# Position bias built inside the causal stage, and V products over 128 rows

### What is the reference?

```python
# x: [64 sequences, 128 positions, 128 features]; ctx: [64, 77, 128]; 16 heads of 8
x = x + self_attention(layernorm(x))                      # softmax(q k / sqrt(8)) v, biases
x = x + cross_attention(layernorm(x), ctx)                # 77 keys a sequence, biases
x = x + expert_choice_ffn(layernorm(x))                   # 16 experts, gated
x = x + causal_attention_with_rope(layernorm(x))
q, k, v = layernorm(x) @ wq, ctx @ wk, ctx @ wv           # the last cross attention
bias = rel_bias[buckets(mem - tgt)]                       # [16 heads, 128 targets, 77 keys]
x = x + softmax(q k + bias) v @ wo
x = x + token_choice_ffn(layernorm(x))                    # 8 experts, 2 each
```

### What was edited?

The work of relative_bias moves into attention. The two small matmuls, the copy of the line and turn64 come ahead of the loop; the line is stored in slot 20; the 30 window loads follow two to a slot from slot 22; the activation that makes bias stands in slot 50, and biasT is made in 18 pieces of 512 columns in slots 50 to 67. The V products of every stage take all 128 rows of v_ones and probs. In the first three cross groups of each attention, rows 64 to 127 of a v_ones buffer are multiplied by a column that is 1 up to key 77 and 0 behind it, before the new V is written.

```diff
@@ -70,7 +70,7 @@
     return ap[:, bass.ds(b, 1), :].rearrange("p b n -> p (b n)")
 
 
-def attention(nc, c, stages, ahead, *, x_dram, ctx_dram, scratch):
+def attention(nc, c, stages, ahead, *, x_dram, ctx_dram, scratch, lines):
 
 
 
@@ -152,6 +152,19 @@
         both_bias = sb("both_bias", [P, len(stages), D], F32) if biased_any else None
         masked = sb("masked", [P, 2, P], BF16) if causal_any else None
 
+        rel = next((st for st in stages if st.rel), None)
+        if rel:
+            span = P + S_CTX - 1
+            rel.w["bias"] = sb("bias", [P, 4, 4 * S_CTX], BF16)
+            rel.w["biasT"] = sb("biasT", [P, 2, 3, 4 * P], F16)
+            rel.w["turn64"] = sb("turn64", [P, 32], F16)
+            line = sb("line", [H, 2, span], F32)
+            wide = sb("wide", [P, 2, 2, 4, S_CTX], F32)
+            wideT = sb("wideT", [P, 2, 3, 4, P], F32)
+        line_made, line_copied, line_stored = sem("line_made"), sem("line_copied"), sem("line_stored")
+        windows_in, windowsT_in = sem("windows_in"), sem("windowsT_in")
+        bias_done, biasT_high, biasT_low, turn64_done = (sem(x) for x in ("bias_done", "biasT_high", "biasT_low", "turn64_done"))
+
         ring = a.ps(f"{name}_ps_ring", [P, 3, 2, 512])
         ps_o = a.ps(f"{name}_ps_o", [P, 512])
         ps_a = a.ps(f"{name}_ps_a", [P, 512])
@@ -177,6 +190,7 @@
         v_done = sem("v_done")
         ones_done = sem("ones_done")
         cleared = sem("cleared")
+        cut_done = sem("cut_done")
         masked_done = sem("masked_done")
         s_made, max_done = sem("s_made"), sem("max_done")
         turn_made, turn_done = sem("turn_made"), sem("turn_done")
@@ -213,6 +227,26 @@
                     for n, rows in enumerate((slice(0, 2 * GB), slice(2 * GB, 6 * GB), slice(6 * GB, B))):
                         sp.dma_start(c.x[:, rows, :], x_dram[:, rows, :]).then_inc(x_in[n], 16)
 
+                def windows():
+
+                    window = lambda u, odd, first, n: bass.AP(lines.tensor, (2 * u + odd) * 4 * 2 * span + first,
+                                                              [[1, n], [2 * span, 4], [1, S_CTX]])
+                    for u in range(2):
+                        yield wide[:, u, 0], window(u, 0, 0, P), windows_in
+                        yield wide[64:P, u, 1], window(u, 1, 0, 64), windows_in
+                        yield wide[0:64, u, 1], window(u, 1, 64, 64), windows_in
+
+                    windowT = lambda half, jj, u: bass.AP(
+                        lines.tensor, (2 * half + jj) * 4 * 2 * span + span + 32 * (2 - u) - (96 - S_CTX), [[1, 32], [2 * span, 4], [1, P]])
+                    for jj in range(2):
+                        for part in range(2):
+                            rows = slice(64 * jj + 32 * part, 64 * jj + 32 * part + 32)
+                            for half in range(2):
+                                for u in range(3):
+                                    yield wideT[rows, half, u], windowT(half, jj, u), windowsT_in
+
+                to_load = windows() if rel else iter(())
+
                 def load_ctx(q):
 
                     cols = GB * S_CTX
@@ -285,6 +319,14 @@
                         sp.dma_start(outT[:, q % 2, 1, :],
                                      bass.AP(rden_dram.tensor, rden_dram[q % 2].offset, [[GB * P, H], [0, HD], [1, GB * P]])
                                      ).then_inc(outT_in[q % 2], 16)
+                    if rel and s == 20:
+                        sp.wait_ge(line_copied, 1)
+                        sp.dma_start(lines, line[:]).then_inc(line_stored, 16)
+                    if rel and s >= 22:
+                        if s == 22:
+                            sp.wait_ge(line_stored, 16)
+                        for tile, src, landed in (w for w in (next(to_load, None), next(to_load, None)) if w):
+                            sp.dma_start(tile, src).then_inc(landed, 16)
                     if s == 24:
                         for tile, src in ahead:
                             sp.dma_start(tile, src).then_inc(ahead_in, 16)
@@ -389,6 +431,11 @@
                             nc.scalar.activation(raw[:, q % 2, :, r * P:(r + 1) * P], ps_o[:].rearrange("p (j t) -> p j t", j=4),
                                                  ACT.Copy).then_inc(raw_done, 1)
 
+                    if rel and s == 50:
+                        act.wait_ge(windows_in, 96)
+                        nc.scalar.activation(rel.w["bias"][:].rearrange("p (u j) n -> p u j n", j=2),
+                                             wide[:].rearrange("p u j g n -> p u j (g n)"), ACT.Copy).then_inc(bias_done, 1)
+
                     if (q := group_at(s, T_AT - 1)) is not None and of(q).causal:
 
                         act.wait_ge(shift_done, nth_causal(q))
@@ -430,6 +477,11 @@
                             act.wait_ge(ones_done, 2)
                         if q >= 3:
                             act.wait_ge(pv_made, 8 * (q - 2))
+                        if of(q).cross and nth_cross(q) <= 3:
+
+                            old = v_ones[64:P, q % 3].rearrange("p b h v -> p (b h v)")
+                            nc.scalar.activation(old, old, ACT.Copy, scale=of(q).w["live"][64:P, 0:1]).then_inc(cut_done, 1)
+                            act.wait_ge(cut_done, nth_cross(q))
                         v_out = v_ones[0:nk, q % 3, :, :, 0:VW:4].rearrange("p b h v -> p (b h) v")
                         nc.scalar.activation(v_out, ps_a[0:nk, :].rearrange("p (b v) -> p b v", v=HD), ACT.Copy).then_inc(v_done, 1)
 
@@ -456,6 +508,13 @@
                         if n == len(stages) - 1:
                             ins.then_inc(both_done, 1)
 
+                if rel:
+                    for v in range(4):
+                        rows = slice(32 * v, 32 * v + 32)
+                        nc.vector.tensor_copy(rel.w["turn64"][rows, :], c.turn[rows, P - 32 - 32 * v:P - 32 * v]).then_inc(turn64_done, 1)
+                    dve.wait_ge(line_made, 2)
+                    nc.vector.tensor_copy(line[:], ps_a[0:H, 0:2 * span].rearrange("p (w n) -> p w n", w=2)).then_inc(line_copied, 1)
+
                 for s in range(last + 1):
                     n = s - S_AT - 1
                     if 0 <= n < PAIRS and n % 2 == 1:
@@ -526,6 +585,19 @@
                                 x_ready(dve, q)
                             nc.vector.bn_stats(stats[:, q % 2, r, :], c.x[:, GB * (q % NG) + r, :]).then_inc(stats_done, 1)
 
+                    if rel and 50 <= s < 68:
+                        k = s - 50
+                        half, u = divmod(k % 6, 3)
+                        full, out = wideT[:, half, u].rearrange("p g n -> p (g n)"), rel.w["biasT"][:, half, u, :]
+                        if k < 6:
+                            if k == 0:
+                                dve.wait_ge(windowsT_in, 16 * 24)
+                            nc.vector.tensor_copy(out, full).then_inc(biasT_high, 1)
+                        else:
+                            low = slice(32, 64) if k < 12 else slice(96, P)
+                            dve.wait_ge(biasT_high, k % 6 + 1)
+                            nc.vector.tensor_tensor(out[low], full[low], out[low], ALU.subtract).then_inc(biasT_low, 1)
+
                     if (q := group_at(s, 34)) is not None:
 
                         dve.wait_ge(sums_in[q % 2], nth(q))
@@ -538,6 +610,11 @@
                     if st.biased:
                         mm(ps_a[:, n * D:(n + 1) * D], st.w["bv"][:, 0:1].to_broadcast([P, P]), st.w["wo"][:], start=True, stop=True
                            ).then_inc(bo_made, 1)
+
+                if rel:
+                    for way in range(2):
+                        mm(ps_a[0:H, way * span:(way + 1) * span], rel.w["rel_bias"][:], rel.w["buckets"][:, way * span:(way + 1) * span],
+                           start=True, stop=True).then_inc(line_made, 1)
 
                 def ring_free(u):
 
@@ -612,6 +689,11 @@
                                        masked[at, jj, 32 * u:P].rearrange("p (g t) -> p g t", g=1).to_broadcast([32, 4, free]),
                                        start=True, stop=False, skip_group_check=True)
                         if st.rel:
+                            if n % (8 * NG) == 0:
+                                pe.wait_ge(bias_done, 1)
+                                pe.wait_ge(biasT_high, 6)
+                                pe.wait_ge(biasT_low, 12)
+                                pe.wait_ge(turn64_done, 4)
                             for u in range(4):
                                 for jj in range(2):
                                     v = (3 - u + 2 * jj) % 4
@@ -657,8 +739,8 @@
                         for jj in range(2):
                             for g in range(4):
                                 j = 2 * half + jj
-                                ins = mm(ps_o[32 * g:32 * g + VW, j * P:(j + 1) * P], v_ones[0:nk, q % 3, r, 4 * j + g, :],
```

(25 more changed lines are left out.)

### What does the profiler show before the change?

How to read it: one execution, slowest core, us unless ns; L and a number is a source line. 1 busy time by engine, 2 the same in 40 slices (tenths; PEclk the granted TensorE clock), 3 DMA queues, 4 the chain that set the end, 5 groups by cost and what they waited for, 6 DMA issues and landing times. The chain is left out here.

```text
span 2292.9 us, 71573 instructions
## 1 busy us (share of the span) xinstructions
PE 1776.5 (77%) x29614; PEld 1176.7 (51%) x29614; DVE 1340.9 (58%) x2806; ACT 1165.5 (51%) x1640; POOL 1167.5 (51%) x1049
## 2 busy tenths in 40 slices
PE   4888889999967937877777418999989999994544
PEld 2555556666656834544554204555555555553533
DVE  2777764555466776866655235777765444433762
ACT  2777775767623424544444104666766666641132
POOL 3455543444233617888888715777775333301124
PEclk9999995889757968989888756999999999975567
DMA  5444443444321112433343342333333333324222
GB/s 167 135 148 134 145 139 109 128 126 131 100 84 23 55 46 67 81 69 69 69 74 50 34 113 79 116 125 126 119 124 113 115 118 112 119 77 133 55 60 46
DMA packets 224975, 225.61 MB, mean 98 GB/s; under 512 B 61808, under 2 KB 171168, under 8 KB 224672
## 3 DMA queue, kind: packets, MB, share of 16 engines
q1 hardware_dynamic: 199328, 201.62, 29.2%
q0 software_dynamic: 25344, 19.62, 6.5%
HBM read 143.12 MB, written 78.42 MB: 97 GB/s over the span
## 5 line engine op out<-in xcount | busy, mean ns | idle before, releaser
L477 DVE TENSOR_REDUCE A_row_max<-A_ps_ring 128x8 bf16<-128x1024 f32 (+1 forms) x512 | 516.6, 1009 | 327.8 <-PE A_ps_ring L563 324.7
L378 ACT ACTIVATE A_probs<-A_ps_ring 128x1024 f32<-128x1024 f32 (+1 forms) x512 | 524.9, 1025 | 310.3 <-PE A_ps_ring L642 305.9
L660 PE MATMUL A_ps_o<-A_probs,A_v_ones 128*32 128x128 f32 (+1 forms) x8192 | 357.2, 296 | 16.7 <-POOL A_probs L365 15.4
L660 PEld LDWEIGHTS A_ps_o<-A_probs,A_v_ones 128*32 128x32 f32 (+1 forms) x8192 | 206.4, 115 | 79.4 <-POOL A_probs L365 18.0
L1493 POOL DMA_INDIRECT M_experts_rows<-table,M_experts_index x144 | 170.6, 1184 | 147.8 <-DMA M_experts_index<-list 105.3
L1507 POOL DMA_INDIRECT acc<-M_experts_res,M_experts_index x128 | 214.9, 1679 | 43.9 <-issue 43.6
L578 PE MATMUL A_ps_ring<-A_q_parts,A_k_parts 32*128 32x128 f16 x4096 | 217.3, 227 | 0.0
L642 PE MATMUL A_ps_ring<-A_max_rows,sel 32*128 32x128 bf16 x4096 | 214.0, 225 | 0.2 <-issue 0.2
L563 PE MATMUL A_ps_ring<-A_k_parts,A_q_parts 32*128 32x128 f16 (+1 forms) x4096 | 192.9, 214 | 22.8 <-ACT A_probs L378 20.0
L563 PEld LDWEIGHTS A_ps_ring<-A_k_parts,A_q_parts 32*128 32x128 f16 x4096 | 114.3, 96 | 155.6 <-issue 135.8
L1577 ACT ACTIVATE M_experts_act_g<-M_experts_ps_g 128x512 f32<-128x512 f32 x128 | 75.8, 594 | 190.2 <-PE M_experts_ps_u L1755 188.7
(11 more groups left out here) (228 smaller groups left out, 3944.1 us busy)
## 6 DMA issues: line engine op xcount, KB each, us to landing
A_q_parts<-parts_q SPq DMA_DIRECT2D x128, 256.0 KB, 3.2
parts_q<-A_q_both SPq DMA_DIRECT2D x64, 256.0 KB, 2.1
A_k_parts<-parts_k SPq DMA_DIRECT2D x64, 256.0 KB, 3.2
numerators<-A_raw SPq DMA_DIRECT2D x64, 256.0 KB
A_outT<-numerators SPq DMA_DIRECT2D x64, 256.0 KB, 3.2
A_outT<-reciprocals SPq DMA_DIRECT2D x64, 256.0 KB, 3.3
A_k_parts<-parts_k SPq DMA_DIRECT2D x64, 154.0 KB, 2.9
parts_k<-A_k_both SPq DMA_DIRECT2D x32, 256.0 KB, 3.3
```

The costliest lines, as they stand in the source:

```text
L378: nc.scalar.activation(probs[0:nk, n % 4, :], ring[0:nk, (2 * s) % 3].rearrange("p j n -> p (j n)"), ACT.Exp, scale=scale).then_inc(exp_do ...
L477: nc.vector.tensor_reduce(row_max[:, b % 2, 2 * half:2 * half + 2, 0:4], ring[:, (2 * s + 1) % 3, :, 0:4 * nk].rearrange("p j (g k) -> p j ...
L660: ins = mm(ps_o[32 * g:32 * g + VW, j * P:(j + 1) * P], v_ones[0:nk, q % 3, r, 4 * j + g, :], probs[0:nk, n % 4, (4 * jj + g) * P:(4 * jj ...
```

### How fast was the old version?

| what | value |
|---|---|
| median of 3 runs | 2288.22 us (2284.24 to 2310.7) |
| the profiled execution | 2294.69 us, span 2292.9 us |
| mean granted TensorE clock | 0.849 |
| PE / DVE / ACT / POOL busy | 77% / 58% / 51% / 51% of the span |
| V products, mean of one, 128 rows and 77 rows (both at clock 1.00) | 279 ns and 279 ns |
| first cross stage, 440 to 520 us | PE busy 74.04 of 80 us, granted clock 0.86 |
| causal stage, 1520 to 1600 us (31 slots) | PE busy 73.88, DVE 59.72, ACT 55.03 of 80 us, clock 1.00 |
| last cross stage, 1850 to 1950 us (39 slots) | PE busy 94.25, DVE 48.06, ACT 62.03 of 100 us, clock 1.00 |
| line copy ahead of the bias windows | 0.57 us on DVE |

### What did the forecast say?

Bounds: the 29.6 us position-bias block ahead of the second attention, and TensorE in the attention stages (0.92 to 0.94). 2288 - 28 (block) + 4 (moved work) + 7 (scalings) = 2271 us, less 14 (clock): 2257 us, range 2238 to 2276.

### Faster or slower?

The kernel now needs 1.3% less time.

| | before | with the change |
|---|---|---|
| median | 2286.23 us (4 runs, 2277.18 to 2310.7) | 2250.4 us (4 runs, 2245.4 to 2255.03) |
| ratio, 95% interval | | 0.9865 [0.9824, 0.9906] |
| profiled execution | 2294.69 us, span 2292.9 us | 2245.4 us, span 2243.7 us |
| mean granted TensorE clock | 0.849 | 0.887 |

A forecast was written before the change was run, and what follows sets the result against it.

The forecast's parts named there:

- The block that went: Position-bias block ahead of the second attention, 29.6 us without attention work: removed except its short head, about 28 us leave the path.
- The clock of the first cross stage: First cross stage, granted clock 0.71 to 0.93: 128-row V products might restore it, even chance, up to 29 us, 14 entered.
- The end of the last cross stage: Last cross stage: the prediction took its granted clock to hold 1.00 and gave no separate gain there.
- The work moved into the causal stage: 18 causal slots: moved DVE work (1.76 + 6.73 us) and 1.23 us activation, a third to a half showing, cost 4 us.
- The six scalings: ScalarE, three in each attention, between two exponentials of a slot: about 2.0 us long, costing 1 to 1.5 each, 7 in all.
- The way to a slower kernel: Causal stage: 30 window transfers delay every group, 16 x 2 us, beside 12 us of scalings: 2304 us; slower, chance 0.01.

### Why was the prediction right, and where its terms were off?

The kernel is faster for two reasons: the block of 29.6 us ahead of the second attention is gone, for 14.0 us more in the causal stage, and the V products over 128 rows keep TensorE at full clock in the first cross stage, where the first attention fell from 650.6 to 621.0 us. Ten runs each give 1.0% for the rows alone (ratio 0.9897) and 1.0% for the move alone (0.9899). Together that is more than the 1.35% of the whole change (0.9 to 1.8%), which was measured in another session; the three were not run side by side.

The prediction gave 2257 us (2238 to 2276), a gain below 2% being the likeliest; measured were 2250.4 us and a ratio of 0.9865. The direction, the range and the two sources of the gain were right. That the number came within 7 us is in part luck. In the profiled pair the two costs were some 12 us above what had been entered for them (14.0 us for 4 and 10.9 for 7, with 1.9 us in both), and the gain from the rows was larger too: 14 us had been entered, and without the scalings the first attention is 32.8 us and the last cross stage 11.1 us shorter than before.

**The block that went: right.** About 28 us were to leave the path. In the traces the second attention begins 30.8 us sooner after the first one has ended: the block itself is 29.6 us, from 1328.39 to 1357.99 us, and its short head now runs beside the 5.22 us memset.

**The clock of the first cross stage: right in cause, undersized.** An even chance of up to 29 us had been entered as 14. The V products over 128 rows hold the granted clock at 1.00 (2.4 GHz) from 360 to 600 us (0.93 to 1.00 over all five traces with 128 rows), where it was 0.71 to 0.93, a mixture of 1.00 and 0.50; the first attention fell from 650.6 to 621.0 us, 29.6 us, after paying for its scalings. With the rows alone, and the bias block left in place, the kernel took 2266.23 us against 2297.47 us, clock 1.00 and first attention 622.2 us; the mean clock of the whole kernel was 0.876 to 0.883 in its 10 runs, against 0.842 to 0.867 in 25 of before. With the bias move alone and 77 rows the clock fell to 0.73 to 0.91 again. With 96 rows it was 0.90 to 1.00 and the first attention 632.6 us. With 128 rows and no scalings it was 0.93 to 0.98, so these are not the cause. The busy row would not have told it: TensorE was busy for 76.84 of 80 us at the clock of 0.71, and for 71.10 of 80 us at 1.00. The Trainium skill, "TensorE: Matmul & The Clock Gate", Part 1, states that the clock has two levels, set by how busy the array has been lately; the traces agree on the two levels (0.50 and 1.00 in stretches of 20 us). That busy time sets the level is not borne out by these two rows, where more of it stands beside the lower clock.

**The end of the last cross stage: left out.** The prediction took this stage to be at full clock with 77 rows and entered nothing for it. Its middle is, and why 77 rows do there and not in the first cross stage is not shown. But its last 40 us ran at 0.50 in the trace of before (180 V products from 2040 to 2080 us), and in that of the bias move alone as well (208 from 2020 to 2060 us). In none of the five traces with 128 rows does a stretch of 20 us at 0.50 hold a V product at the end of a cross stage. With 128 rows and no scalings this stage takes 347.4 us for 358.5; with the scalings 3.9 us of these 11.1 are left.

**The work moved into the causal stage: the term that failed most.** For the making of bias and biasT inside the loop 4 us had been taken, a third to a half of 9.7 us of work in slots with VectorE busy for 0.75. It cost 14.0 us (372.0 to 386.0). Without the 18 pieces that make biasT the stage takes 372.7 us, so 13.3 us are theirs. The sum had taken their durations from the block, where GpSimd stood still. In the causal stage GpSimd is busy for three quarters of the time (61.64 of 80 us from 1520 to 1600 us in the trace of before), and a piece that meets it ends only after it. VectorE in the timeline of the change (start, length):

```profile
1421.14 1.46 DVE L595 CAST A_biasT<-A_wideT 128x512 f16<-128x512 f32 x1
...
1425.12 0.40 DVE L595 CAST A_biasT<-A_wideT 128x512 f16<-128x512 f32 x1
...
1430.52 1.51 DVE L595 CAST A_biasT<-A_wideT 128x512 f16<-128x512 f32 x1
...
1438.42 1.59 DVE L599 TENSOR_TENSOR A_biasT<-A_wideT,A_biasT 32x512 f16<-32x512 f32 x1
...
1442.48 0.68 DVE L599 TENSOR_TENSOR A_biasT<-A_wideT,A_biasT 32x512 f16<-32x512 f32 x1
```

GpSimd at the same times:

```profile
1421.04 1.28 POOL L396 TENSOR_TENSOR A_q<-A_q,A_q_rot 128x512 f32<-128x512 f32 x1 [0.22 <-DVE A_q_rot L557]
1422.29 1.26 POOL L407 TENSOR_SCALAR_AFFINE_SELECT A_probs<-A_probs 128x1024 f32<-128x1024 f32 x1
1425.87 1.15 POOL L355 TENSOR_TENSOR A_q_both<-A_q,A_q_both 128x512 f16<-128x512 f32 x1 [2.32 <-ACT A_q_both L496]
...
1430.48 1.27 POOL L370 TENSOR_TENSOR A_outT<-A_outT 128x512 f32<-128x512 f32 x1
...
1438.38 1.09 POOL L407 TENSOR_SCALAR_AFFINE_SELECT A_probs<-A_probs 128x1024 f32<-128x1024 f32 x1 [1.78 <-ACT A_probs L420]
...
1443.04 1.09 POOL L407 TENSOR_SCALAR_AFFINE_SELECT A_probs<-A_probs 128x1024 f32<-128x1024 f32 x1 [1.41 <-ACT A_probs L420]
```

The cast at 1421.14 starts 0.10 us behind a GpSimd instruction and ends at 1422.60, 0.28 us after that one's end at 1422.32; the cast at 1430.52 likewise (1432.03 and 1431.75). The cast at 1425.12 and the subtraction at 1442.48 find GpSimd idle and take 0.40 and 0.68 us. All 18 pieces fit: the eight long ones (1.08 to 1.66 us) start at most 0.3 us after a GpSimd instruction and end 0.28 us (casts) or about 0.55 us (subtractions) after its end, and the ten short ones (0.40 to 0.69 us) start with GpSimd idle or within 0.1 us of its end. The next row maximum on VectorE comes later for it, and TensorE and ScalarE after that: in the stretch of the pieces (1421 to 1478 us) ScalarE waited 24.5 us for the transposed scores, in an equally long stretch of before 15.5 us. Eighteen maxima over the same tile in place of the pieces, 12.1 us of VectorE work of even length beside the same GpSimd (651 to 679 ns each), cost the stage only 2.8 us. So the 8.5 us that the casts and subtractions take beside an idle GpSimd would have fitted; the waits drew them out to 18.1 us, and that did not fit. They account for 6.0 of the 10.5 us between the two kernels; the rest is not explained. The Trainium skill, "SBUF — State Buffer", "Who interferes with whom", states that VectorE and GpSimd share a port pair, that a cast can take it for its whole length, that a VectorE instruction with two inputs in SBUF contends with a GpSimd instruction that reads SBUF, and that a reduction on trn2 never contends; the lengths here agree (0.40 and 1.51 us for a cast, 0.68 and 1.66 for a subtraction, 0.65 to 0.68 for a maximum).

**The six scalings: undersized.** For the six ScalarE instructions that multiply rows 64 to 127 of v_ones by the column of ones and zeros, 7 us had been entered. Without them the kernel takes 2240.07 us, and its span is 10.9 us shorter than with them (2232.8 for 2243.7). The length of one was right (2.00 us). What the sum left out is the clock behind it: TensorE stands idle for 1.92 to 2.68 us, waiting for the next exponential, and over the 10 us from the start of a scaling the granted clock was 0.66 to 0.83 in 27 of 30 cases, where without scalings it was 1.00. 7.2 of the 10.9 us lie in the last cross stage; the rest is within the scatter of single traces.

**The way to a slower kernel did not come.** It needed the 30 window loads to hold up each of the 16 causal groups by 2 us. They did not: without the pieces, but with all loads, the stage is 0.7 us longer than before.

The median moved by 36 us and the profiled spans by 49 us: the kernel with 77 rows varies from run to run, and its clock with it (on one chip 2265.97 us at a mean clock of 0.867 to 2309.98 us at 0.842), while the same kernel with 128 rows in its cross stages took 2260.91 to 2273.59 us.

### What carries over to other kernels?

A padded contraction can be the cheaper one: look at the granted clock of each stage, and where it wavers while a similar stage with fuller products holds 1.00, try wider products before anything is trimmed. Count what the padding needs, too: with 96 rows and six scalings the kernel took 2274.35 us, with 77 rows and none 2269.61 us (medians of ten runs). Price work that moves into a loop by who is busy there, not by its length in a quiet block: a cast or a two-input operation of VectorE beside a busy GpSimd took two to four times as long, and a reduction did not. Compare kernels whose clock wavers by many runs, or stage by stage; one pair of profiles overstated this gain by 13 us, and one and the same first attention took 621.0 to 629.0 us in three traces.

### What did the runs show of the hardware that was not expected?

- The granted clock of one and the same stage followed how many rows the V products use: over 80 us, 77 rows 0.71 to 0.93 (two traces), 96 rows 0.90 to 1.00 (one), 128 rows 0.93 to 1.00 (five), with an equal mean of 279 ns a product over 77 and 128 rows where the clock was 1.00.
- The scatter went with it: 44 us between the fastest and the slowest run with 77 rows, 19 us with 96, 13 us with 128 (25, 10 and 10 runs on one chip).
- With 77 rows the V products at the end of the last cross stage ran at a clock of 0.50 (180 of them over 40 us before), in its middle at 1.00.
- A cast of 128 x 512 took 0.40 us beside an idle GpSimd and up to 1.51 us beside a busy one; a maximum over the same tile 0.65 to 0.68 us throughout.
- A single 2.00 us instruction on ScalarE in a full slot left TensorE idle for 1.92 to 2.68 us (30 cases, five traces), and the 10 us from its start had a mean clock of 0.66 to 0.83 in 27 of them, where without it the clock was 1.00.
